# Row-maximum pieces in tiles of 32 columns, and another order of the head loop

## What was changed

Three things change. Each half of a piece, a matmul with 64 stationary columns, is done as two with 32 columns, so that a piece is four matmuls in four column tiles; the triangular additions of a piece (64 columns wide) are likewise done in tiles of 32 and come after all of its four. The order of the list of TensorE in the loop changes: the third group of scores of head h and the first of head h + 1 now stand together, and the mask turn (`max_rows`) stands before them, behind piece 2. ScalarE and VectorE follow: ScalarE copies the mask rows before the second exponential of the head and evacuates the values after it; VectorE does the top-k work behind pieces 3 and 4.

```diff
 def loop_misc(h):
     uses = []
+    if 1 <= h + 1 < NH:
+        uses.append(("max", h + 1))
     if (h + 7) % HB == 0 and 2 <= (h + 7) // HB < NHB:
         uses.append(("gates", (h + 7) // HB))
-    if 1 <= h + 1 < NH:
-        uses.append(("max", h + 1))
...
-                for half, (q, r) in enumerate((RUN0[n], RUN1[n])):
-                    o = S1[i % 2][CH * half:CH * half + CH, :]
-                    key = KEYS[q][0] + BW * r
-                    mm = pe.matmul(o, qstack[0:P - 1, h, Q_AT[q]:Q_AT[q] + CH], kstack[0:P - 1, h % RING, key:key + BW],
-                                   start=True, stop=(r > 0), tile_position=(0, CH * half))
-                    if r == 0:
-                        mm = pe.matmul(o[:, 0:CH], idb[:, CH * half:CH * half + CH], tri_sb[:], start=False, stop=True,
-                                       tile_position=(0, CH * half))
+                for quad in range(4):
+                    q, r = (RUN0, RUN1)[quad // 2][n]
+                    at, o = 32 * quad, S1[i % 2][32 * quad:32 * quad + 32, :]
+                    key, q0 = KEYS[q][0] + BW * r, Q_AT[q] + 32 * (quad % 2)
+                    mm = pe.matmul(o, qstack[0:P - 1, h, q0:q0 + 32], kstack[0:P - 1, h % RING, key:key + BW],
+                                   start=True, stop=(r > 0), tile_position=(0, at))
+                for quad in range(4):
+                    at, o = 32 * quad, S1[i % 2][32 * quad:32 * quad + 32, :]
+                    if (RUN0, RUN1)[quad // 2][n][1] == 0:
+                        mm = pe.matmul(o[:, 0:CH], idb[:, at:at + 32], tri_sb[:], start=False, stop=True, tile_position=(0, at))
                 mm.then_inc(s1_done, 1)
...
+            scores(0, 0)
             for h in range(NH + 1):
+                uses = loop_misc(h)
                 if h < NH:
-                    scores(h, 0)
-                uses = loop_misc(h)
+                    scores(h, 1)
                 if h + 2 < NH:
                     piece(h + 2, 0)
                 if h >= 1:
                     values(h - 1, 2)
                 if h + 2 < NH:
                     piece(h + 2, 1)
+                    piece(h + 2, 2)
+                for what, i in uses:
+                    if what == "max":
+                        max_rows(i)
+                if h < NH:
+                    scores(h, 2)
                 for what, i in uses:
                     if what == "gates":
                         gates(i)
-                if h < NH:
-                    scores(h, 1)
+                if h + 1 < NH:
+                    scores(h + 1, 0)
                 if h + 2 < NH:
-                    piece(h + 2, 2)
+                    piece(h + 2, 3)
...
                 if h < NH:
                     values(h, 0)
-                if h + 2 < NH:
-                    piece(h + 2, 3)
-                for what, i in uses:
-                    if what == "max":
-                        max_rows(i)
-                if h < NH:
-                    scores(h, 2)
                 if h + 2 < NH:
                     piece(h + 2, 4)
                 if h < NH:
...
                 if h < NH:
                     exponential(h, 0)
-
-                if 1 <= h < NH - 2:
-                    evacuate(h - 1)
+                for what, i in uses:
+                    if what == "max":
+                        max_rows(i)
                 if h == NH:
                     roots(0)
                 if h < NH:
                     exponential(h, 1)
-                for what, i in uses:
-                    if what == "max":
-                        max_rows(i)
+
+                if 1 <= h < NH - 2:
+                    evacuate(h - 1)
                 if h < NH:
                     exponential(h, 2)
...
-                if gating and step == 0:
-                    biased(bt)
-                for n in range(2, NP_):
+                if h + 2 < NH:
+                    piece(h + 2, 2)
+                for n in range(3, NP_):
                     if h + 2 < NH:
                         piece(h + 2, n)
-                    r = n - 2 + 2 * (step % 2)
-                    if gating and n - 2 < HB // 2:
+                    if gating and step == 0 and n == 3:
+                        biased(bt)
+                    r = n - 3 + 2 * (step % 2)
+                    if gating:
```

## The computation

```python
gate = jnp.einsum('bshd,bnhd->bhsn', q, kmean)       # chunk means, 32 chunks of 64 tokens
_, topk_idx = jax.lax.top_k(gate, TOPK)              # after future = -1e30, own = +1e30
allowed = jnp.take(sel, q_chunk, axis=-1) & causal[None, None]
scores = jnp.einsum('bshd,bthd->bhst', q, k) * scale
scores = jnp.where(allowed, scores, NEG)
p = jax.nn.softmax(scores, axis=-1)
o = jnp.einsum('bhst,bthd->bshd', p, v)
```

## Baseline

| | |
|---|---|
| median of 3 runs | 370.99 us (368.57 to 371.32) |
| profiled execution, its own time | 369.19 us |
| its span, slowest core | 367.0 us (all cores 359.0 to 367.0 us) |
| TensorE (PE) busy, whole span | 326.5 us, 89% |
| VectorE / ScalarE / GpSimd busy | 253.6 us / 180.7 us / 112.6 us |
| 240 to 280 us (head loop): PE / DVE / ACT busy | 40.00 / 29.89 / 27.07 us of 40.00 |
| granted TensorE clock in that stretch | 1.00 |

### Its profile

One profiled execution on the slowest core, in us unless ns is written; L12 is line 12 of the kernel. 1 busy time (PEld: TensorE's weight loads), 2 busy tenths in 40 slices (PEclk: granted clock), 3 DMA queues, 4 the chain that ended last, 5 costly groups with the idle time before them and its releaser, 6 DMA issues.

```text
span 367.0 us, 7446 instructions; the slowest of 8 cores (359.0 to 367.0 us)
## 1 busy us (share of the span) xinstructions
PE 326.5 (89%) x2914; PEld 207.0 (56%) x2914; DVE 253.6 (69%) x614; ACT 180.7 (49%) x262; POOL 112.6 (31%) x91
## 2 busy tenths in 40 slices
PE   1899189659996989699999999999999999999986
PEld 1788158437884868573455555554555555555544
DVE  3735697695789879067867778677786777766533
ACT  1600133124334364512566766667666666666760
POOL 0172724844474895130101603012030120500120
PEclk9999659969998996989999999999999999999999
DMA  7973825935292975596121231322213223131001
GB/s 171 321 167 72 308 57 111 333 91 139 92 247 80 134 181 179 112 248 191 46 87 51 81 82 50 88 52 81 83 49 88 57 76 85 48 86 46 0 2 57
DMA packets 29553, 41.54 MB, mean 113 GB/s; under 512 B 9664, under 2 KB 20672, under 8 KB 28496
## 3 DMA queue, kind: packets, MB, share of 16 engines
q1 hardware_dynamic: 29520, 41.08, 43.1%
HBM read 33.36 MB, written 7.71 MB: 112 GB/s over the span
## 4 chain that ended last, share of the span: by engine, by line
PE 58%; DVE 12%; DMA 12%; POOL 7%; issue 6%; SPq 3%; ACT 1%; POOLq 0%; DVEq 0%
PE ps L739 16%; PE ps L706 14%; PE ps L725 13%; DMA stat_rows<-arena 5%; DMA vall<-x 3%; DVE qstack L1186 3%; DMA maskq<-stat_rows 3%; PE ps L681 3%; DVE arena L1264 3%; PE ps L820 2%; POOL qstack L1518 2%; DVE xl L1227 2%; POOL arena L422 2%; POOL arena L1510 1%; POOL arena L1511 1%
## 5 line engine op out<-in xcount | busy, mean ns | idle before, releaser
L1382 DVE TENSOR_REDUCE arena<-ps 128x1 f32<-128x512 f32 x160 | 109.9, 689 | 49.0 <-PE ps L709 37.4
L1085 ACT ACTIVATE arena<-ps 128x1024 f32<-128x1024 f32 (+1 forms) x96 | 88.1, 918 | 35.0 <-PE ps L725 34.2
L739 PE MATMUL ps<-arena,vall 128*17 128x256 f32 (+3 forms) x1024 | 66.9, 310 | 0.1
L706 PE MATMUL ps<-kstack,qstack 127*64 127x512 bf16 x320 | 64.4, 402 | 0.8 <-DVE arena L1382 0.7
L725 PE MATMUL ps<-qstack,kstack 128*128 128x256 bf16 (+3 forms) x512 | 57.3, 238 | 0.0
L725 PEld LDWEIGHTS ps<-qstack,kstack 128*128 128x128 bf16 x512 | 34.9, 98 | 21.3 <-ACT arena L1085 9.1
L429 POOL TENSOR_SCALAR maskq<-arena 128x256 bf16<-128x256 f32 x7 | 7.5, 1070 | 117.3 <-DVE arena L1375 117.2
L739 PEld LDWEIGHTS ps<-arena,vall 128*17 128x17 f32 x1024 | 27.3, 96 | 23.8 <-issue 20.6
L609 PE MATMUL ps<-xh,wh 128*128 128x512 f32 x64 | 27.6, 431 | 13.5 <-DVE xl L1227 13.5
L706 PEld LDWEIGHTS ps<-kstack,qstack 127*64 127x64 bf16 x320 | 17.9, 106 | 36.4 <-issue 25.2
L632 PE MATMUL ps<-wh,xh 128*128 128x512 f32 x64 | 27.0, 422 | 8.0 <-ACT vall L971 8.0
(11 more groups left out here) (159 smaller groups left out, 534.0 us busy)
## 6 DMA issues: line engine op xcount, KB each, us to landing
k_parts<-arena SPq DMA_DIRECT2D x16, 384.0 KB, 4.9
kstack<-k_parts SPq DMA_DIRECT2D x32, 192.0 KB, 3.1
kstack<-k_parts SPq DMA_DIRECT2D x32, 128.0 KB, 3.0
qstack<-xt SPq DMA_DIRECT2D x3, 1024.0 KB, 9.9
arena<-rope SPq DMA_DIRECT2D x4, 512.0 KB, 16.5
qstack<-x SPq DMA_DIRECT2D x2, 1024.0 KB, 7.8
kstack<-k_parts SPq DMA_DIRECT2D x32, 64.0 KB, 2.9
maskq<-stat_rows SPq DMA_DIRECT2D x3, 512.0 KB, 5.2
```

The source lines that it names most:

```text
L706: mm = pe.matmul(o, qstack[0:P - 1, h, Q_AT[q]:Q_AT[q] + CH], kstack[0:P - 1, h % RING, key:key + BW], start=True, stop=(r > 0), tile_posi ...
L739: mm = pe.matmul(PV[32 * r:32 * r + VW, q0:q1], v4[:, h, j, :], prob[:, i % PROBS, at:at + q1 - q0], start=(j in PV_FIRST), stop=(j in PV_ ...
L1085: nc.scalar.activation(prob[:, i % PROBS, 0:WIDTH[g]], s2_pair(i)[:, 0:WIDTH[g]], ACT.Exp, scale=float(HD) ** -0.5).then_inc(exp_done, 1)
L1382: nc.vector.tensor_reduce(mxp[:, h % 2, n:n + 1], S1[i % 2], AX.X, ALU.max).then_inc(s1_read, 1)
```

## Timing with the edit

The kernel now needs 13.8% more time.

| | before | after |
|---|---|---|
| median | 369.95 us (368.57 to 371.32, 4 runs) | 421.36 us (418.9 to 423.83, 4 runs) |
| ratio to before | | 1.138, 95% interval 1.133 to 1.143 |
| span, slowest core | 367.0 us | 419.0 us (all cores 407.5 to 419.0) |
| PE / DVE / ACT busy in 240 to 280 us | 40.00 / 29.89 / 27.07 us | 31.25 / 22.14 / 20.16 us |
| granted TensorE clock, 240 to 280 us | 1.00 | 0.96 |

The change makes the kernel slower by 51 us. TensorE was busy for no longer than before (322.4 us over the whole span, 326.5 before), but it is no longer always busy in the head loop. Some executions of every kernel come out longer, with a lower granted clock on the cores of one die; in what follows a median is over all executions and a ratio leaves these out.

The account below looks back on a forecast made before the run. The prediction took TensorE to bound the head loop before, and a serial loop after: 6.9 us a head, 1.35 more, over 28 to 30 heads 37 to 40 us, less a little for merges and gates: 408 us, range 394 to 424 us.

Parts of the forecast that it names:

- The drain: Head loop on TensorE: each change of tile shape costs 0.13 us; eight of twelve vanish, 1.0 us per head.
- The serial loop: Head loop: first scores, maxima, mask turn, copy and second exponential run in series, 6.9 us a head, 1.35 more than before.
- The number of heads, and what merges and gates give back: Head loop: 28 to 30 heads add 37 to 40 us, of which merges and gates in the waits return a little.
- The total: Whole kernel: 408 us, range 394 to 424 us; chance of slower by over 1% 0.87.
- The way to the other side: Head loop: VectorE and ScalarE run ahead, no loop closes, 31 us of drains return, about 343 us; chance faster 0.09.

## Afterwards

### Why the prediction was right in its mechanism and short by 13 us

The kernel went from 370 us to 421 us because the new order puts the second exponential of a head, the copy of the next head's mask rows, the turn of these rows on TensorE, and VectorE's maxima into one serial loop with the first scores. An ordinary head takes 6.96 us instead of 5.56, and TensorE waits 1.33 us in it for that exponential alone. With the exponential put ahead of the copy, and nothing else altered, a head took 5.98 us and the kernel 385.5 us; with the maxima taken ahead of the reduction of piece 1, 6.38 us and 399.2 us; with both, 5.41 us and 365.8 us.

**The drain, the time lost at each change of tile shape: right.** The prediction read 0.13 us from one piece. With the 32-column pieces alone six changes went away, a head fell from 5.56 to 4.82 us, 0.12 us each, and the kernel to 348.4 us. The Trainium skill says in "TensorEngine Tiling (Array Packing)", Key Properties, that changing the tiling mode, and not just the tile, drains the TensorE; the trace agrees: 0.34 us from a 64-column piece to the 32-column turn, 0.22 us from a 32-column one.

**The serial loop and its length: right.** The prediction went once round the loop and added up its steps. Predicted 6.9 us a head, measured 6.96. Term by term, predicted and measured: first scores to the start of the reduction of piece 1, 4.02 and 3.99 us; reduction to the end of the maxima 0.77 and 0.77; to the turn (given as 0.1 for semaphores) 0.10; turn to copy 0.43 and 0.42; copy 0.58 and, to the start of the exponential, 0.60; exponential 1.02 and, to the first scores, 1.08.

**The number of heads, and what merges and gates give back: right to 2.5 us.** The prediction had 37 to 40 us for 28 to 30 heads, a little less for merges and gates, and 408 us is 37 more than the 371 us before. From the first to the last mask copy the slowest core took 177.25 us before and 224.92 us after, 47.7 us more. Without the 8.2 us of the long heads that is 39.5 us. A head with a merge (every fourth) went from 6.19 to 7.38 us, 1.19 instead of 1.40: that is what fell into the waits.

**The total: the step that was short is the sum, for it held no term for TensorE's clock.** It took every head at 2.4 GHz, since the clock was 1.00 all through the loop before. The same waits that the sum counted let the clock fall to 1.2 GHz in part of some heads; on the slowest core five heads took 1.4 to 2.1 us longer, 8.2 us. With extra matmuls in the wait, and the loop's length untouched, the clock was 1.00 from 200 us on, the long heads were gone on six of eight cores (on the two others only the first one or two intervals of the loop were long), and the medians fell from 421.4 to 416.4 us. The Trainium skill ("TensorE: Matmul & The Clock Gate", What's actually happening) puts it that the throttled state is the default and that activity releases it; the trace agrees in the main: the clock was 0.96 in three stretches of 40 us of the changed kernel, with TensorE busy for 29.5 to 31.3 us of each, and 1.00 in all four of the kernel with the extra matmuls, with 34.6 to 35.0 us; a fourth stretch of the changed kernel, with 30.0 us, had 1.00 as well. The spans of the slowest cores differ by 52.0 us, 15 more than the 37 of the sum: 8.2 us are the clock and 2.5 the loop. Of the rest, 2.3 us stand before the first mask copy (170.3 and 172.6 us on the two slowest cores), which is within the spread between cores: all eight lie at 162.2 to 170.3 us before and at 161.8 to 172.6 after. The last 2.0 us stand behind the last copy (19.5 and 21.5 us, much the same on every core). They come from the new order as well: with the exponential ahead of the copy this part took 20.5 us, and with the old order and the 32-column pieces 19.5.

**The way to the other side: did not happen.** The rival outcome, 343 us, supposed that VectorE and ScalarE run so far ahead that the loop does not close. They can't, as each of them waits in the loop: in a head of the changed kernel ScalarE sat idle for 2.69 us before the copy, VectorE for 2.66 us before the reduction of piece 3. The tile change without the new order brought most of this gain, at 348.4 us.

### What to carry to other kernels

Before groups of work are put next to each other to save an engine its changes of state, go round the loop of waits once, across all engines and in the order of each one's list, and add up its links; an engine that is full before the change says nothing about that loop. A change with two parts is priced part by part: here one part was worth 21 us alone, and the other cost 73 us on top of it (421.4 less 348.4). Nor do the two simply add up: the new order without the narrow pieces cost 82 us. And where a forecast makes TensorE wait in every head, its clock belongs in the sum.

### What the runs showed that had not been expected

- The clock fell to 0.96 in the changed kernel although no single wait of TensorE in the loop was over 1.33 us (5 long heads on the slowest core). With the new order and the 64-column pieces it was 0.91, with 13 long heads on the slowest core, at a like busy time (31.25 and 31.00 of 40 us). The longest wait there was 1.67 us; why this kernel has more long heads is open.
- Redundant matmuls made a kernel faster: with 576 more of them, set in a wait, the median went from 421.4 to 416.4 us.
- With one step of ScalarE and one of VectorE moved, the new order with the 32-column pieces came to 365.8 us, just under the kernel before, though it still waits for the mask copy in each head.
